# Routed experts: twelve row gathers ahead of the first scatter instead of eight, and sixteen landing buffers instead of twelve

## What was changed

Two constants of the expert stage change. `AHEAD` is the number of steps by which the gathers run ahead of the scatters on GpSimd, and `GU` the number of buffers that the gathers land in; a gather into a buffer waits until the pair that used it `GU` pairs ago has been transposed, ranked and weighted. The buffers lie in a part of SBUF that the layer before has done with. The number of output slots and weight slots (`U`) stays 8.

```diff
     U = 8
     G = 4
-    GU = 12
-    AHEAD = 8
+    GU = 16
+    AHEAD = 12
```

## What the kernel has to compute

```
probs = softmax(x @ router_w.T)
topk_w, topk_ids = top_k(probs, 8);  topk_w = topk_w / sum(topk_w)
xb = rows of x grouped by expert, at most 64 per expert
h  = silu(xb @ w_gate) * (xb @ w_up)          # per expert, F = 96
y  = h @ w_down                               # per expert
routed = for each token: sum over its experts of topk_w * y
out = layernorm(x + routed + shared_expert(x))
```

## Baseline

| | |
|---|---|
| median of 3 runs | 1289.62 us (1289.04 to 1290.75) |
| profiled execution | 1290.79 us, span of its trace 1289.1 us |
| routed experts, GpSimd's first gather to its last scatter | 1144.87 to 1233.27 us |
| sum stage, first row read to the end | 1235.59 to 1289.1 us |
| granted TensorE clock, 1160 to 1200 us | 1.00 |
| granted TensorE clock, 1200 to 1220 us | 0.58 |
| granted TensorE clock, 1220 to 1240 us | 0.50 |
| GpSimd busy, 1160 to 1180 us | 13.99 of 20.00 us |

### Profiler output for the unedited kernel

The page is one execution under the profiler, slowest core; times in us unless marked ns, Lnnn a source line. Parts: engine busy times, 40 slices in busy tenths (PEclk is TensorE's granted clock), DMA queues, the critical chain, the costliest instruction groups (busy, mean ns, idle before and its releaser), DMA issues. The chain is left out here.

```text
span 1289.1 us, 19319 instructions
## 1 busy us (share of the span) xinstructions
PE 1189.2 (92%) x5225; PEld 719.6 (56%) x5225; DVE 992.3 (77%) x3345; ACT 830.7 (64%) x1342; POOL 693.7 (54%) x848
## 2 busy tenths in 40 slices
PE   6999979958999999999999999999999997579867
PEld 5888854423545455545544555555455554458867
DVE  6999945646888888888888888888888877856446
ACT  2444432247778787887887887878878875535335
POOL 4887840224555545545455455454554576647775
PEclk9999989969999999999999999999999999769669
DMA  2000000040000200200200200200200020336553
GB/s 92 2 1 2 2 26 1 0 155 1 1 1 10 81 1 2 90 0 1 90 1 1 91 1 1 91 1 1 97 1 1 1 82 1 59 82 196 157 181 91
DMA packets 41881, 54.52 MB, mean 42 GB/s; under 512 B 13573, under 2 KB 31463, under 8 KB 41776
## 3 DMA queue, kind: packets, MB, share of 16 engines
q1 hardware_dynamic: 34608, 41.49, 10.0%
q0 software_dynamic: 7168, 11.81, 3.1%
HBM read 39.37 MB, written 24.66 MB: 50 GB/s over the span
## 5 line engine op out<-in xcount | busy, mean ns | idle before, releaser
L754 PE MATMUL bank<-xt,wf 128*128 128x512 f32 x512 | 241.0, 593 | 1.5 <-ACT c_second L957 1.5
L957 ACT ACTIVATE c_second<-bank,wf 128x512 f32<-128x512 f32 x256 | 175.6, 688 | 95.9 <-PE bank L754 82.6
L829 PE MATMUL bank<-c_second,wf 128*128 128x512 f32 x512 | 230.2, 592 | 0.0
L453 DVE TENSOR_SCALAR c_third<-bank,c_ln_mv,c_ln_rstd 128x128 f32<-128x128 f32 x512 | 174.6, 404 | 18.4 <-POOL c_ln_rstd L446 13.8
L433 DVE BATCH_NORM_STATS2 c_ln_st<-bank 128x6 f32<-128x128 f32 x512 | 114.0, 285 | 74.5 <-PE bank L426 74.5
L829 PEld LDWEIGHTS bank<-c_second,wf 128*128 128x128 f32 x512 | 97.0, 190 | 120.5 <-issue 120.5
L754 PEld LDWEIGHTS bank<-xt,wf 128*128 128x128 f32 x512 | 92.1, 190 | 94.0 <-issue 93.2
L446 POOL TENSOR_TENSOR c_ln_rstd<-c_ln_var,mhalf 128x4 f32<-128x4 f32 x128 | 132.4, 1034 | 10.0
L1379 POOL TENSOR_TENSOR c_first<-c_first 128x512 f32<-128x512 f32 x64 | 81.0, 1265 | 101.6 <-ACT c_first L989 101.6
L1396 POOL TENSOR_TENSOR c_third<-c_third,xt 128x512 f32<-128x512 f32 x64 | 81.9, 1280 | 75.3 <-ACT c_third L1011 75.3
L1404 POOL TENSOR_TENSOR c_third<-c_third,xt 128x512 f32<-128x512 f32 x64 | 81.4, 1271 | 64.5 <-ACT c_third L1032 64.5
(11 more groups left out here) (223 smaller groups left out, 2523.9 us busy)
## 6 DMA issues: line engine op xcount, KB each, us to landing
contrib<-zeros SPq DMA_DIRECT2D x32, 512.0 KB, 5.0
c_first<-in_wgu SPq DMA_DIRECT2D x32, 192.0 KB
c_first<-in_wd SPq DMA_DIRECT2D x32, 96.0 KB
wf<-in_w SPq DMA_DIRECT2D x8, 258.0 KB, 2.9
wf<-in_w SPq DMA_DIRECT2D x8, 256.5 KB, 2.9
xt<-in_xt SPq DMA_DIRECT2D x8, 256.0 KB, 5.2
rows<-base SPq DMA_DIRECT2D x8, 256.0 KB, 4.4
out<-c_third SPq DMA_DIRECT2D x32, 64.0 KB, 1.6
```

The costliest lines, as they stand in the source:

```text
L453: ts = dve.tensor_scalar(L.xn[:, c % L.ring, j, :], L.fwd[:, j * D:(j + 1) * D], L.mv[:, j, 0:1], L.rstd[:, c % 2, j:j + 1], ALU.subtract, ...
L754: pe.matmul(b_h[j % 2][:], k.wf1[:, g % 2, j * P:(j + 1) * P], k.xt[:, at(c)], start=True, stop=True).then_inc(hp_done, 1)
L829: mm = pe.matmul(b_g[:], k.wf2[:, g % 2, j * D:(j + 1) * D], h[:, c % 2, j, :], start=j == 0, stop=j == NF - 1)
L957: act.activation(h[:, c % 2, j, :], b_h[j % 2][:], ACT.Gelu_apprx_tanh, bias=k.wf1[:, g % 2, FF + j:FF + j + 1]).then_inc(hg_done, 1)
```

## Measured

About level: a run takes 0.34% less time than it did.

The changed kernel took 1286.93 us in the median of 9 runs (1283.17 to 1289.28), the kernel before 1290.75 us beside it (1288.21 to 1294.13): a ratio of 0.9966, 95% interval 0.9955 to 0.9977, which is about 4.4 us less (3.0 to 5.8); the two medians differ by 3.8 us. The profiled execution took 1287.02 us, with a span of 1284.0 us where the one before had 1289.1.

What follows compares the result with a forecast made beforehand. The prediction took GpSimd's queue of indirect transfers to bound the stage: four gathers moved into idle time ahead of the first scatter save 5.1 us, so 1289.62 - 5.1 = 1284.5 us, range 1283.3 to 1287.2.

Steps and rivals of the forecast that it cites:

- GpSimd's queue sets the pace: Routed experts' stage: it ends by the sum of GpSimd's issues behind the first scatter, 23 gathers and 32 scatters before.
- a gather costs 0.98 us and a gap of 0.30: GpSimd's queue: price of one gather's issue; four cost about 5.1 us and fit in the idle 5.92 us.
- the full price of four gathers: GpSimd's queue: 19 gathers instead of 23 behind the first scatter, so the last scatter starts 5.1 us earlier.
- The time forecast: Whole kernel: 1289.62 - 5.1 = 1284.5 us, range 1283.3 to 1287.2; faster by over 0.2% had chance 0.86.
- the first scatter starts near 1162 us: GpSimd: four gathers fit in idle time, so the first scatter stays near 1162; the last moves to near 1227.2.
- the sum stage only shifts: Sum stage behind the experts: paced by GpSimd's own row reads, then runs out as before; only its start moves.
- the last output comes about 10 us after the last gather's issue: Last pair: gather starts near 1210.6 us, output near 1221, in time for the last scatter near 1227.2.
- the eight output slots: Output slots stay eight: they hold TensorE back from about the 23rd pair, with some microseconds to spare at the end.
- The rival that the prediction named: TensorE: slot waits bring half clock from about 1196 us, fourteen steps at 2.40 us; about 1290 us; no separate chance.

## Looking back

### Why the prediction was right, and where it was off

The main cause: the stage of the routed experts ends when GpSimd has issued its 32 gathers and 32 scatters one after the other, and the change fills the time in which this queue stood idle ahead of the first scatter. That idle time was 5.92 us in the trace before and only the 0.30 us gap between issues after; the stage took 88.40 us of the queue before and 82.48 after. When four gathers that nobody reads were added behind the last real one, the kernel took 1291.68 us, 5.35 more than with the lead of twelve alone in the same comparison (1286.33), and the gain was gone.

- That GpSimd's queue sets the pace held. With twelve slots for outputs and destinations instead of eight, TensorE kept its full clock from 1195 to 1205 us where the changed kernel had 0.72, its last output came 7.2 us ahead of the last scatter's issue, and the time did not move (1286.35 us, against 1286.33 with eight slots and the same lead and buffers). That TensorE had waited 4.5 us for gathers before, much the same as the gain, is a coincidence: with twelve slots it waited 3.6 us for gathers again, and the gain stayed.
- That a gather costs 0.98 us and a gap of 0.30, four 5.1 us, held: the four added ones that nobody reads took 5.06.
- That the gain would be the full price of four gathers, 5.1 us, was the term that was sized on one trace. The measured gain was 4.4 us (3.0 to 5.8), so 5.1 is not excluded, but the idle time that a lead of eight leaves seems to differ between executions. The time forecast, 1284.5 us, was 2.4 us below the 1286.93 measured: 1.1 of them because it was counted from a median of 1289.62 us, where the kernel before had 1290.75 beside the changed one, and 1.3 because the medians differ by 3.8 and not by 5.1; the result lies 0.3 us inside the upper end of the range. An estimate from the five traces with longer leads: the ninth gather's issue ended 11.26 us after the first one began in the trace before, and the first scatter followed 0.89 us behind the first output; by these, a lead of eight would have idled 2.1, 5.5, 5.5, 5.1 and 4.7 us in them, and with the 5.92 the mean is 4.8, or 4.5 above the gap. In the changed kernel's own trace the first output was ready at 1158.73 us and not at 1161.15, while its first gather started 1.35 us later; there the lead of eight would have lost only those 2.1 us. Part of it is TensorE's clock: from the first pair's transpose to its output it took 7.02 us in the trace before, with a clock of 0.50 from 1156 to 1158 us, and 5.36 in the changed kernel's, with 1.00.
- That the first scatter starts near 1162 us and the last near 1227.2 held in the trace: 1162.78 and 1227.72. The way there was another, and the closeness in part luck: the prediction let the first output set the start, with 0.8 us of the idle time left over; here that output had been ready for 4 us, and the scatter came when the thirteenth gather's issue had ended at 1162.48, from a first gather that had started 1.35 us later. That the sum stage only shifts held too, but for half a microsecond (53.51 us before, 52.97 after).
- That the last output comes about 10 us after the last gather's issue, near 1221, failed. That issue started at 1210.92 us, near the 1210.6 forecast, and the output was there at 1225.75, 14.8 us later and 2 us ahead of its scatter. The prediction looked for the limit at the eight output slots, from about the 23rd pair; it came first at the eight destination slots on VectorE, which waited 13.3 us in ten places for earlier scatters to land, where it had waited 0.8 us before: 0.39 us at the 20th pair, 2.35 at the 21st. TensorE stood behind it, and its clock was 0.50 from 1200 us on. The rival that the prediction named, half clock from about 1196 us, thus happened nearly as told and came within 2 us of mattering; it did not, because half clock began near 1199.5 us with eleven steps left, and the rival had it begin at 1196 with fourteen.
- With a lead of sixteen gathers the late outputs did matter: the first scatter came at 1168.73 us, the queue waited 3.73 us for outputs near its end, and the kernel took 1290.68 us, ratio 0.9996 to the kernel before (0.9982 to 1.0010).
- The sixteen landing buffers were not needed for the gain: the lead of twelve with twelve buffers took 1286.33 us (ratio 0.9974, 0.9962 to 0.9986), and its queue of 82.78 us had no wait for a buffer.

### What to carry to other kernels

Where one queue issues both the loads and the stores of a pipeline, look for the time in which it is idle before the first store can go, and put as many loads there as fit, not more: here four filled it, and with eight the stores came later, their slots held up the engines that feed them, and the gain was gone. Sum up what the queue has left to issue after that point, and compare the end with the last result's arrival, before believing in a wait elsewhere, however long; here an engine at half clock that still delivered 2 us early cost nothing. Take the idle time from several executions if it lies between two events that move on their own.

### What the runs showed of the hardware

The row of an indirect transfer on GpSimd is the cost of issuing it, and it varied little: 0.94 to 1.07 us for the gathers and scatters of this stage in all six kernels but for a first gather of 1.25, and 0.94 to 0.99 for the four gathers that nobody read. The sum stage's reads took 0.99 us for the most part, and a few of them up to 1.51. The data came later: a scatter landed 2.2 to 4.0 us after its start in the changed kernel, and these landings, not the rows, are what VectorE waited for. The Trainium skill, "Perfetto Trace Analysis", section "DMA Instruction — SWDGE (GPSIMD)", says the same, that the profile's end of such an instruction is the end of making its descriptors and not of moving the data; by the landing times the trace agrees.

TensorE's state meant little to the time: with twelve slots for outputs and destinations it was at clock 1.00 until 1210 us, with eight it was at 0.50 from 1200, and GpSimd's stage from the first gather on was 82.68 us (1145.01 to 1227.69) and 82.48.
